# Projecting the input rows inside the edge part of a graph and expert kernel, and making the routing constants in the gate part

### What does this kernel compute?

```python
def _layernorm(x, axis=-1, eps=1e-05):
    m = jnp.mean(x, axis=axis, keepdims=True)
    v = jnp.var(x, axis=axis, keepdims=True)
    return (x - m) / jnp.sqrt(v + eps)
...
    def _gcn_norm(row, col, n):
        deg = jax.ops.segment_sum(ew, col, num_segments=n)
        dis = jnp.where(deg > 0, jax.lax.rsqrt(deg), 0.0)
        return dis[row] * dis[col]

    def _gcn_conv(z, W, b, row, col, n):
        h = z @ W
        msg = h[row] * norm[:, None]
        return jax.ops.segment_sum(msg, col, num_segments=n) + b
...
        z = _gcn_conv(x, W0, b0, row, col, n)
        z = _batchnorm(jax.nn.relu(z), g0, bt0)
        z = _gcn_conv(z, W1, b1, row, col, n)
        z = _batchnorm(jax.nn.relu(z), g1, bt1)
...
        gate_logits = x @ gate_w + gate_b
        topk_vals, topk_idx = jax.lax.top_k(gate_logits, K)
        topk_w = jax.nn.softmax(topk_vals, axis=-1)
        h = jax.nn.relu(jnp.einsum('bsh,ehf->bsef', x, w1) + b1)
        expert_out = jnp.einsum('bsef,efh->bseh', h, w2) + b2
...
    x = x + _L0_gnn_ref(_layernorm(x, axis=-1), edge_index, L0_gnn_W0, ...)
    x = x + _L0_ffn_ref(_layernorm(x, axis=-1)[None], L0_ffn_gate_w, ...)[0]
```

### What does the change do?

Three things are moved. In the edge part, x and W0 are loaded, the columns' mean is taken out of W0 by two small constant matrices, and the raw rows are transposed and projected between the steps of the edges: the first 2 pairs before the count of the window heads, 7 pairs behind it, 2 in each window, the last 3 behind the windows. The rows' statistics are taken by VectorE in the same part, and the unscaled products stay in SBUF. The input part is now only the scaling of these products by the row's two factors into the high and the low part, tile by tile. The constants of the route part are made in the gate part (GpSimd between its additions). In the route part the small load of the expert bias comes ahead of the two large transfers and is turned around behind the rank matmuls, the padding mask is applied once to the sum of the one-hots, and the table that gives each slot tile its expert is a count on 16 columns and one matmul instead of four operations on one partition.

```diff
-def edge_stage(nc, m, src, dst, columns):
+def edge_stage(nc, m, src, dst, columns, x, w0):
     ROW = 4 * P
+    FIRST, HEADS, EACH = 2, 7, 2
+    EARLY, LATER = 20, 26
...
+        def projected(i):
+
+            first = FIRST + HEADS + EACH * i
+            return range(min(first, NB + 1), min(first + EACH, NB + 1) if i < WT else NB + 1)
...
+                sp.dma_start(w_raw[:], w0.rearrange("(k p) n -> p k n", p=P)).then_inc(s_w, 16)
+                for b in range(3):
+                    load_x(b)
...
+                for b in range(3, NB):
+                    load_x(b)
...
+                act.wait_ge(s_wc, 1)
+                act.activation(w_mid[:].rearrange("p k n -> p (k n)"), hp[0][:], ACT.Copy).then_inc(s_w_kept, 1)
+
+                def project(b):
+                    if b < NB:
+                        n = tiles_of(b)
+                        act.wait_ge(s_tr, b + 1)
+                        wait(act, s_h, b - 1)
+                        act.activation(lhs[b % 2][:, 0:n].rearrange("p t k n -> p (t k n)"), xt_ps[:, 0:n * D], ACT.Copy).then_inc(s_lhs, 1)
+                    if b >= 1:
+                        a = b - 1
+                        n = tiles_of(a)
+                        act.wait_ge(s_h, a + 1)
+                        act.activation(h_at(2 * a, n), hp[a % 2][:, 0:n * D].rearrange("p (t d) -> p t d", t=n), ACT.Copy).then_inc(s_h_kept, 1)
+
+                for b in range(FIRST + HEADS):
+                    project(b)
...
+                    for b in projected(i):
+                        project(b)
...
+                act.wait_ge(s_mv, NT)
+                act.activation(ln_root[:], mv[:, :, 1], ACT.Sqrt, bias=m.eps[:, 0:1]).then_inc(s_ln_root, 1)
...
+                def moments(first, end):
+                    for t in range(first, end):
+                        if t % 2 == 0:
+                            dve.wait_ge(s_x[t // 2], 16)
+                        dve.bn_stats(st[:, t, :], x_at(t).rearrange("p t d -> p (t d)")).then_inc(s_st, 1)
+
+                def variances(first, end):
+                    for t in range(first, end):
+                        dve.wait_ge(s_st, t + 1)
+                        dve.bn_aggr(mv[:, t, :], st[:, t, :]).then_inc(s_mv, 1)
+
+                moments(0, 6)
...
+                moments(6, EARLY)
                 for w in range(3):
                     find(w)
+                moments(EARLY, LATER)
...
                 copy_keys(WT - 1)
+                moments(LATER, NT)
+                variances(0, NT)
...
+                dve.wait_ge(s_ln_root, 1)
+                step.later(dve.reciprocal(m.rstd[:], ln_root[:]))
...
+                pe.wait_ge(s_mean, 2)
+                pe.wait_ge(s_w, 16)
+                for i in range(2):
+                    for k in range(2):
+                        last = pe.matmul(hp[0][:, i * D:(i + 1) * D], (off_mean if i == k else minus)[:], w_raw[:, k, :], start=(k == 0), stop=(k == 1))
+                last.then_inc(s_wc, 1)
+
+                def project(b):
+                    if b < NB:
+                        pe.wait_ge(s_x[b], 16)
+                        if b == NB - 1:
+                            pe.wait_ge(s_zero, 1)
+                        if b == 0:
+                            pe.wait_ge(s_const, 3)
+                        wait(pe, s_lhs, b)
+                        for t in range(tiles_of(b)):
+                            for c in range(2):
+                                last = pe.transpose(xt_ps[:, t * D + c * P:t * D + (c + 1) * P],
+                                                    x_at(2 * b + t)[:, :, c * P:(c + 1) * P].rearrange("p t d -> p (t d)"), m.ident[:])
+                        last.then_inc(s_tr, 1)
+                    if b >= 1:
+                        a = b - 1
+                        if a == 0:
+                            pe.wait_ge(s_w_kept, 1)
+                        pe.wait_ge(s_lhs, a + 1)
+                        wait(pe, s_h_kept, a - 1)
+                        for t in range(tiles_of(a)):
+                            for k in range(2):
+                                last = pe.matmul(hp[a % 2][:, t * D:(t + 1) * D], lhs[a % 2][:, t, k, :], w_mid[:, k, :], start=(k == 0), stop=(k == 1))
+                        last.then_inc(s_h, 1)
+
+                for b in range(FIRST):
+                    project(b)
                 pe.wait_ge(s_above, ROWS)
                 for w in range(WT):
                     for c in range(ROWS):
                         last = pe.matmul(row_ps[:, w:w + 1], above[:, c, w * P:(w + 1) * P], one16[:], start=(c == 0), stop=(c == ROWS - 1))
                 last.then_inc(s_head_rows, 1)
+                for b in range(FIRST, FIRST + HEADS):
+                    project(b)
...
+                    for b in projected(i):
+                        project(b)
                 degrees(WT - 1)
+                for b in projected(WT):
+                    project(b)
...
-def input_stage(nc, m, x, w0):
-
...
+        by = ctx.enter_context(nc.sbuf_tensor("row_scale", [P, NT], F32))
+        s_by, s_hi, s_lo = (m.sem(n) for n in ("row_scale_ready", "h0_hi_ready", "h0_lo_ready"))
...
-                for b in range(NB):
-                    pool.wait_ge(s_rstd, b + 1)
-                    for t in range(tiles_of(b)):
-                        last = pool.tensor_scalar(xs[b % RING][:, t, :], xs[b % RING][:, t, :], mv[b % 3][:, t, 0:1], rstd[b % 3][:, t:t + 1],
-                                                  ALU.subtract, ALU.mult)
-                    last.then_inc(s_xn, 1)
...
+                dve.tensor_tensor(by[:], m.dis[:], m.rstd[:], ALU.mult).then_inc(s_by, 1)
+                dve.wait_ge(s_by, 1)
+                for t in range(NT):
+                    dve.wait_ge(s_hi, t + 1)
+                    dve.scalar_tensor_tensor(out=m.h[:, t, 1, :], in0=m.h0[:, t, :], scalar=by[:, t:t + 1],
+                                             in1=m.h[:, t, 0, :].bitcast(F32), op0=ALU.mult, op1=ALU.subtract).then_inc(s_lo, 1)
...
+                act.wait_ge(s_by, 1)
+                for t in range(NT):
+                    act.activation(m.h[:, t, 0, :], m.h0[:, t, :], ACT.Copy, scale=by[:, t:t + 1]).then_inc(s_hi, 1)
...
+                pool.iota(rank_i[:], pattern=[[-1, NE]], base=NE, channel_multiplier=0).then_inc(s_ready, 1)
+                pool.iota(column_i[:], pattern=[[1, SLOT_COLUMNS]], base=0, channel_multiplier=0).then_inc(s_ready, 1)
+                pool.iota(row_i[:], pattern=[[0, 1]], base=1, channel_multiplier=1).then_inc(s_ready, 1)
+                pool.iota(spare_i[:], pattern=[[0, SPARES], [P, DUMMY]], base=2 * NPAD + 1, channel_multiplier=1).then_inc(s_ready, 1)
+                step(pool.memset(m.valid[:], 1.0))
+                pool.affine_select(out=m.valid[:, NT - 1:NT], in_=m.valid[:, NT - 1:NT], compare_op=ALU.is_gt, fill=0.0, base=LAST,
+                                   pattern=[[0, 1]], channel_multiplier=-1).then_inc(s_ready, 1)
...
+                    if b == 1:
+                        step(pool.memset(m.below[:], 1.0))
+                        step.later(pool.affine_select(out=m.below[:], in_=m.below[:], compare_op=ALU.is_gt, fill=0.0, base=0,
+                                                      pattern=[[1, P]], channel_multiplier=-1))
+                        step.later(pool.memset(m.all_ones[:], 1.0))
+                    if b == 3:
+                        step.later(pool.memset(m.slot_lo[:], 255.0))
+                        step.later(pool.memset(m.slot_hi[:], 255.0))
+                    if b == 5:
+                        step(pool.memset(m.earlier[:], 0.0))
+                    if 6 <= b < 5 + CT:
+                        d = b - 5
+                        step(pool.affine_select(out=m.earlier[:, 0:CT, :], in_=m.earlier[:, 0:CT, :], compare_op=ALU.not_equal, fill=1.0, base=-NE * d,
+                                                pattern=[[NE, CT], [1, NE]], channel_multiplier=-1))
+                    if 5 + CT <= b < 5 + 2 * CT:
+                        d = b - (5 + CT)
+                        step(pool.affine_select(out=m.earlier[:, CT:NT, :], in_=m.earlier[:, CT:NT, :], compare_op=ALU.not_equal, fill=1.0, base=NE * d,
+                                                pattern=[[0, NT - CT], [1, NE]], channel_multiplier=-1))
...
+                dve.wait_ge(s_ready, 5)
+                dve.tensor_copy(m.rank[:], rank_i[:]).then_inc(s_constant, 1)
+                dve.tensor_copy(m.column[:], column_i[:]).then_inc(s_constant, 1)
+                dve.tensor_copy(m.row1[:], row_i[:]).then_inc(s_constant, 1)
+                dve.tensor_copy(m.spare[:], spare_i[:].rearrange("p a b -> p (a b)")).then_inc(s_constant, 1)
+                dve.tensor_scalar(m.far[:], m.valid[:], -30000.0, 30000.0, ALU.mult, ALU.add).then_inc(s_constant, 1)
...
+                sp.dma_start(rows1[:], eb1.rearrange("e (c p) -> (e c) p", p=P)).then_inc(s_b1, 16)
```

(184 more changed lines are left out.)

54 lines of the change are left out of this document (13 added, 41 removed).

### What does the profiler show before the change?

How to read it: one execution, slowest core, us unless ns; L and a number is a source line. 1 busy time by engine, 2 the same in 40 slices (tenths; PEclk the granted TensorE clock), 3 DMA queues, 4 the chain that set the end, 5 groups by cost and what they waited for, 6 DMA issues and landing times. The chain is left out here.

```text
span 2232.9 us, 40243 instructions
## 1 busy us (share of the span) xinstructions
PE 1957.2 (88%) x12388; PEld 1624.2 (73%) x12388; DVE 1143.5 (51%) x2698; ACT 1074.1 (48%) x1864; POOL 476.4 (21%) x409
## 2 busy tenths in 40 slices
PE   1589999999999999689999999999635999999940
PEld 1467777777777777578888888887524999999940
DVE  6667776777777776462222222221766333333348
ACT  0357777777777777472222222222722444444434
POOL 5660000000000000000000000000541666666634
PEclk9999999999999999899999999999867999999975
DMA  3324111111111111252222222221885889889868
GB/s 98 76 74 158 53 65 54 63 67 53 65 61 59 65 53 65 75 157 68 84 84 84 84 81 79 78 82 42 289 272 141 212 210 213 210 212 213 212 172 253
DMA packets 147542, 264.11 MB, mean 118 GB/s; under 512 B 21294, under 2 KB 113708, under 8 KB 147300
## 3 DMA queue, kind: packets, MB, share of 16 engines
q1 hardware_dynamic: 122252, 219.50, 28.6%
q0 software_dynamic: 24864, 40.34, 11.3%
q10 hardware_dynamic: 312, 2.92, 0.4%
HBM read 175.05 MB, written 94.09 MB: 121 GB/s over the span
## 5 line engine op out<-in xcount | busy, mean ns | idle before, releaser
L684 PE MATMUL sum_ps_b<-h,counts 128*128 128x512 f32 x2401 | 653.8, 409 | 0.0
L1167 PE MATMUL sum_ps_p<-h,wide 128*128 128x512 f32 x2401 | 559.4, 393 | 8.8 <-DVE wide L1101 8.8
L1167 PEld LDWEIGHTS sum_ps_p<-h,wide 128*128 128x128 f32 x2401 | 449.0, 189 | 100.9 <-DVE wide L1101 9.2
L684 PEld LDWEIGHTS sum_ps_b<-h,counts 128*128 128x128 f32 x2401 | 423.3, 189 | 71.8
L707 ACT ACTIVATE counts<-group_ps 128x784 fp32r<-128x784 f32 x392 | 323.6, 825 | 201.4 <-PE group_ps L675 201.4
L1253 POOL MEMSET gate_w_sb<- 128x256 f32 x1 | 0.3, 306 | 1405.6 <-POOLq L333 1405.6
L637 DVE TENSOR_TENSOR lo_onehot<-iota,loT 128x1024 bf16<-128x1024 f16 x392 | 269.4, 687 | 0.0
L675 PEld LDWEIGHTS group_ps<-key_onehot,lo_onehot 128*128 128x128 bf16 x3136 | 176.5, 116 | 101.1 <-issue 83.8
L675 PE MATMUL group_ps<-key_onehot,lo_onehot 128*128 128x98 bf16 x3136 | 227.0, 215 | 5.8 <-DVE lo_onehot L637 5.8
L631 DVE TENSOR_TENSOR key_onehot<-key_table,keyT 128x784 bf16<-128x784 f16 x392 | 219.7, 560 | 2.3 <-PE group_ps L675 1.2
L1734 PE MATMUL ye_ps<-ew,hidT 128*128 x904 | 213.7, 380 | 0.0
(11 more groups left out here) (244 smaller groups left out, 2111.5 us busy)
## 6 DMA issues: line engine op xcount, KB each, us to landing
ew_now<-in_L_ffn_w SPq DMA_DIRECT2D x113, 512.0 KB, 4.5
counts<-count_bytes SPq DMA_DIRECT2D x49, 784.0 KB, 3.3
bytes_in<-counts SPq DMA_DIRECT2D x49, 784.0 KB, 4.4
y_parts<-moe_sums SPq DMA_DIRECT2D x48, 256.0 KB, 3.4
ew<-in_L_ffn_w SPq DMA_DIRECT2D x4, 2048.0 KB, 18.9
moe_sums<-zero_row POOLq DMA_DIRECT2D x1, 6784.0 KB, 22.6
z_t<-zt_b SPq DMA_DIRECT2D x49, 128.0 KB, 1.7
zt_in<-z_t SPq DMA_DIRECT2D x49, 128.0 KB, 2.1
```

Of the source, the lines that this page charges most:

```text
L684: last = pe.matmul(s.sum_ps[1 - r][:], counts[1 - r][:, h, :], m.h[:, h, :, :].rearrange("p a d -> p (a d)"), start=(h == 0), stop=(h == N ...
L1167: last = pe.matmul(s.sum_ps[r][:], counts[r][:, h, :], m.h[:, h, :, :].rearrange("p a d -> p (a d)"), start=(h == 0), stop=(h == NT - 1))
```

### What were the times without the change?

| what | value |
|---|---|
| median of 3 executions | 2231.49 us |
| the profiled execution, its own time | 2234.7 us |
| span of its profile | 2232.9 us |
| mean granted TensorE clock, share of full | 0.95 |
| TensorE busy | 1957.2 us (88%) |
| VectorE busy | 1143.5 us (51%) |
| ScalarE busy | 1074.1 us (48%) |
| GpSimd busy | 476.4 us (21%) |

### Did it help?

The edit saved 2.3% of the run time.

The changed kernel takes 2181.06 us (median of 4 executions, 2179.14 to 2184.51) where the kernel before takes 2230.63 (2229.58 to 2231.64, 4 executions on the same chip). The ratio is 0.9773, with a 95% interval of 0.9762 to 0.9785, so it is faster by 49.6 us.

What follows compares the result with a forecast made beforehand. Both changed places were taken as serial stretches between barriers, so what leaves them leaves the time. Front 83 - 26 - 26 = 31 us, route 16, less 3 for gate and build: 44 us, giving 2187 us, range 2174 to 2203.

Steps and rivals of the forecast that it cites:

- The scaling that stays of the input part: Input part: only a scaled split of 49 tiles stays, about 26 us with barriers and first tile, instead of 83.
- The edge part grows: Edge part: added projection and statistics move its end to about 105 instead of 79, 26 us longer.
- The seven windows: Edge part: each window needs about 6.4 us of TensorE where gathers come every 5, some 10 us longer in all.
- VectorE's remaining statistics: End of the edge part: 23 tiles of statistics at 0.37 and 49 combinations, an estimated 15 us after the last keys.
- The few us for the loads and for W0: Edge part: loads of x in front of the gathers and the wait for W0 may cost a few us more.
- The bias wait: Route part: VectorE and TensorE wait 8.07 us for the bias, loaded behind a large copy; this goes.
- The expert table: Route part: four operations of 1.1 us for the expert table nearly go.
- Constants and masks: Route part: another 4 us go with the constants and masks, within a route gain of 16 us.
- The gate part: Gate part: may lose 1 or 2 us to GpSimd's constants.
- The build part behind a pause: Start of the build part: it follows a pause of TensorE, which may cost 1 or 2 us of clock.
- The stores of the sync queue: End of the route part: the 16 us gain stays just short of where the sync queue's stores would end the part.
- The strongest way to be slower: Edge part: TensorE stays at 3.62 us matmul a pair, windows stretch to 12 us, about 2238 us; slower given 0.02.

### Why was the prediction right?

The main cause of the measured 50 us is that TensorE's projection of the input rows runs while the edge steps wait for their gathers. With the projection left in the same part but behind the windows, and all else as changed, the kernel took 2216.6 us instead of 2181.1: 35.5 us lost. With the whole old front and only the gate and route parts changed it took 2213.7, so folding the mean into the weights and splitting off the scaling, without the overlap, would have gained nothing (2.9 us slower). The second cause is the gate and route parts, worth 14.3 us by the medians with that half alone (17.6 by the landmarks of its trace).

- **The scaling that stays of the input part.** Forecast 26 us instead of 83; measured 23.9. VectorE and ScalarE take about 0.40 us a tile side by side, and the 49 tiles (19.5 us) set the length. The forecast took half of the 0.88 us that two tiles show, which was a little too much, as the two overlap.
- **The edge part grows.** Forecast 26 us; measured 25.5, from 79.07 to 104.57. Its terms were less exact than the sum, and that the sum came out so close is in part luck. The seven windows were said to grow by some 10 us, as each needs about 6.4 us of TensorE where gathers come every 5; from first to last key copy they take 10.5 us more (36.9 against 26.4). But the growth is not spread over them. The first three spacings are 16.3 us together, as before (16.1), so there the projection is hidden. The last three take 6.87 us each, 20.6 together against 10.3: the last gather is issued at 70.3 us, and VectorE then waits 3.5 to 4.9 us for TensorE each time. Six pairs at a spacing of 2.17 us are 13.0 us, so by this estimate only some 3 us of them were hidden there. VectorE's remaining statistics were put at 15 us: they took 10.8 (23 at 0.33 us, then 49 combinations at 0.07 each, where pairs with waits between them had shown 0.12), but 3.7 us of other steps around them had no term. The few us for the loads and for W0 were 4.6 at the first key copy.
- **The bias wait.** Forecast: its 8.07 us go. They went, and more hung on them: with the wait put back into the changed kernel TensorE waits 13.6 us, since a bias that is loaded behind the large copy is in use only 26 to 27 us into the part, whatever VectorE has done by then. Turning it around later was enough: with the load alone put back behind the copy the kernel took 2182.9 us. Without this step, the quicker constants and masks would have ended in the same wait.
- **The expert table.** Forecast: four operations of 1.1 us nearly go. The stretch from the count to the first slot one-hot fell from 19.31 to 14.84 us, 4.5 us.
- **Constants and masks.** This term of the sum was mis-sized: forecast 4 us, measured 6.7. The part's first reduction comes 0.03 us after the first issue on the sync queue, where it came 3.65 us after it, and the steps from there to the one-hots take 12.3 us, not 15.5. Of these 3.1 us the mask is 0.9. Most of the others are three steps over two SBUF tensors, the rest behind the first choice, the rank product of the second and the sum of the one-hots. They took 1.66 us each before, while GpSimd was making its table beside them, and take 0.97 now, with GpSimd idle; five other such steps in that stretch, beside the same table, took 0.97 to 1.11 us even before. The Trainium skill, "SBUF — State Buffer", section "SBUF: two separate sides", says that a VectorE operation with two SBUF inputs and a GpSimd operation that reads SBUF take a shared port pair in turn, each for its whole instruction. These three rows agree with it; the five others do not show it, and no run took this part alone, so the cause of the 2.1 us is not shown.
- **The gate part.** Forecast 1 or 2 us longer; from its first operation to the route part's first issue it takes 68.8 us, not 66.2, so 2.6.
- **The build part behind a pause.** Forecast 1 or 2 us of clock; 0.8 was lost. The granted clock was 0.50, the lower level, in the scaling, where TensorE had nothing to do, and through the first 14 us of the build part, where it had been 0.63 before. For 10.5 us that costs nothing: VectorE's one-hots come every 1.08 us in both kernels, and the first sum matmul starts at the same point. But the last one-hot of the sums comes 749.96 us into the part instead of 749.18. With the old front and only the gate and route parts changed it came at 749.41. That the clock took the 0.8 us is not shown apart.
- **The stores of the sync queue.** The forecast had them end the route part just behind VectorE's gain. So it came: the sync queue's wait for the store of the small weight columns ends at about 1659.8 us and VectorE's last step at 1660.8. Before, there were some 19 us between them. What would make VectorE faster still in this part would gain only about 1 us.

The strongest way to be slower, TensorE at its slow pace through the whole edge part, did not come, but for the first window: there, behind 5.6 us in which TensorE waited, the granted clock was 0.64 on the mean (45 to 53 us) and one pair took 3.38 us of matmul and 1.06 of transposes (once more, behind the count of the window heads, a pair took 3.15). From 53 to 90 us it was 1.00, the upper level, and a pair took 1.89 and 0.60.

### What carries over to other kernels?

An engine that waits for gathers is a place for work that does not depend on them, even if the stage grows by it: here the edge part grew by 25.5 us and 59 us went from the input part. Fit such work to the waits: in the last windows, where no more gathers came, two pairs in each made TensorE the pace and lengthened them by 10.3 us. And a small load that lands late costs only where it is first needed: moving its use behind other work was enough here, without moving the load.

### What did the runs show of the hardware that was not expected?

- A block that is skipped at run time is not free, and its price moved with code elsewhere. VectorE's first step behind the skipped edge-sum blocks (timeline, kernel before, then the changed one):

```profile
935.98 2.82 DVE L981 BATCH_NORM_AGGREGATE bn_mv<-z_stats 128x2 f32<-128x294 f32 x2 [6.48 <-PEq L844]
```

```profile
901.00 2.82 DVE L1007 BATCH_NORM_AGGREGATE bn_mv<-z_stats 128x2 f32<-128x294 f32 x2 [4.38 <-PEq L870]
```

  Over the two such places it waits 10.5 us in the kernel before and 10.8 with only the route half changed, but 8.4 in the changed kernel and in each of the three others that project in the edge part. All of the difference is at the first place. It is more than the 1.4 us by which the changed kernel is shorter from the start of its build part to its gate part, of which the slower start of the build part takes 0.8 back. Why is open; no run took it apart.
- In the run with the bias wait put back, the first pair's matmuls took 3.41 us where the changed kernel, with the same front, took 1.89, and the window heads were counted 2.4 us later. The granted clock reads 1.00 in both from 16.5 to 22.5 us, so that record does not tell the two apart.
